# Two-layer masked attention: layer 1's weighing with the rows as stationary operand, fp32 weights in place, groups of 2048

### Which function is being tuned?

```python
def _L0_gnn_ref(inlayer, inlayer2, adj_mat, W1, w2, b2, w3, b3):
    in_fts = jnp.einsum('ne,he->nh', inlayer2, W1)
    logits = adj_mat * ((in_fts @ w2 + b2)[:, None] + (in_fts @ w3 + b3)[None, :])
    bias_mat = -1e9 * (1.0 - (adj_mat > 0))
    return jax.nn.softmax(leaky_relu(logits, 0.01) + bias_mat, axis=1) @ inlayer

def _L1_gnn_ref(x, adj, beta):
    norm2 = jnp.linalg.norm(x, axis=1, keepdims=True)
    cos = beta[0] * (x @ x.T) / (norm2 @ norm2.T + 1e-07)
    return jax.nn.softmax(cos + (1.0 - adj) * -1e9, axis=1) @ x

x = _layernorm(x + _L0_gnn_ref(x, ..., adj, ...))
x = _layernorm(x + _L1_gnn_ref(x, adj, beta))
```

### Which lines change?

In layer 1 a group has four tiles (2048 weights per partition) instead of two. The rows `mov` become stationary, high half and low half apart, and the weights move past them in 512 columns, three matmuls per tile; the block's sums come out with features on the partitions and are turned back by four fp32 transposes. The upper halves move straight out of the fp32 ring (a step of two bf16 elements). ScalarE writes the exponential into that ring and VectorE masks it in place. The turning of the rows is done for four groups ahead of block 0 and for the others between the groups of block 0; the column totals are added up near the end of block 0. The loops over blocks and groups are written out. Feature 127 is subtracted from each row in place of the mean, which frees that column for the ones.

```diff
-GJ = 2
+GJ = 4
+GW = GJ * BLK
...
-MR = 4
-AHEAD = 4
-E0 = 12
+ER = 4
+LW = 3
+AHEAD = 3
+E0 = 13
...
-            ins = nc.vector.tensor_scalar(x1[:, i, :], y[:, i, :], mv[:, i, 0:1], rstd[:, i:i + 1],
+            ins = nc.vector.tensor_scalar(x1[:, i, :], y[:, i, :], y[:, i, D - 1:D], rstd[:, i:i + 1],
                                           ALU.subtract, ALU.mult)
...
+    def norm_d():
+        dve.wait_ge(s_rn, b + 1)
+        nc.vector.scalar_tensor_tensor(out=n2[:, :], in0=rnorm[:, :], scalar=XS, in1=rstd[:, :],
+                                       op0=ALU.mult, op1=ALU.mult).then_inc(s_step, 1)
...
         @block.tensor
...
+            def turn_rows(k):
+
+                pe.wait_ge(s_xn[k % LS], (k // LS + 1) * 16)
+                wait(pe, s_thi, k)
+                wait(pe, s_tlo, k)
                 for half in range(2):
...
+                    for i in range(GJ):
+                        mm = nc.tensor.matmul(turn[:, half, i * P:(i + 1) * P],
+                                              xn_in[:, k % LS * GJ + i, half * D:(half + 1) * D], ident16[:, :],
                                               start=True, stop=True, skip_group_check=True)
                 mm.then_inc(s_turn, 1)
...
+            def add_up():
+
+                for j in range(JT):
+                    for half in range(2):
+                        mm = nc.tensor.matmul(acc[:, 1, 0:1], mov[:, j, half, :], ones[:, :],
+                                              start=(j == 0 and half == 0), stop=(j == JT - 1 and half == 1),
+                                              skip_group_check=True)
+                mm.then_inc(s_cs, 1)
...
+                for part in range(2):
+                    wait(pe, s_exps, 2 * (b * NG + g) + part - 1)
+                    for j in range(2):
+                        jt = g * GJ + part * 2 + j
+                        for m, (left, right) in enumerate(((0, 0), (0, 1), (1, 0))):
+                            mm = nc.tensor.matmul(scores[:, part, j, :], xnt[:, left, jt * P:(jt + 1) * P],
+                                                  xnt[:, right, b * BLK:(b + 1) * BLK], start=(m == 0), stop=(m == 2))
+                    mm.then_inc(s_scores, 1)
...
-                    for j in range(GJ):
-                        at = 2 * (((q % MR) * GJ + j) * BLK + i * P)
-                        nc.tensor.matmul(acc[:, i, 0:M1N], wts_hi[:, at + 1:at + 2 * P:2],
-                                         mov[:, g * GJ + j, ONE:M1], start=False, stop=False, skip_group_check=True)
-                        mm = nc.tensor.matmul(acc[:, i, 0:XA], low[:, q % MR, j, i * P:(i + 1) * P],
-                                              mov[:, g * GJ + j, ONE:LO], start=False, stop=False, skip_group_check=True)
...
+                pe.wait_ge(s_low, n + 1)
                 for j in range(GJ):
...
+                    jt = g * GJ + j
+                    at = 2 * ((n % ER * GJ + j) * BLK)
+                    tall = wts_hi[:, at + 1:at + 2 * BLK:2]
+                    short = low[:, n % LW, j * BLK:(j + 1) * BLK]
+                    first, last = g == 0 and j == 0, g == NG - 1 and j == GJ - 1
+                    for m, (half, weights) in enumerate(((0, tall), (1, tall), (0, short))):
+                        mm = nc.tensor.matmul(acc[:, b % 2, :], mov[:, jt, half, :], weights,
+                                              start=(first and m == 0), stop=(last and m == 2), skip_group_check=True)
+                mm.then_inc(s_used, 1)
+
+            def turn_back(b):
+
+                pe.wait_ge(s_out, b + 1)
+                wait(pe, s_step, (b - 1) * E1 + 2)
                 for i in range(TB):
...
+                    mm = nc.tensor.transpose(back[:, i, :], turned[:, i * P:(i + 1) * P], ident[:, :])
+                mm.then_inc(s_back, 1)
+
+            pe.wait_ge(s_one, 1)
+            for k in range(AHEAD + 1):
+                turn_rows(k)
             for g in range(AHEAD):
...
+                make_scores(0, g)
+            for n in range(NB * NG):
+                b, g = n // NG, n % NG
+                weigh(b, g)
+                if b == 0 and g + AHEAD + 1 < NG:
+                    turn_rows(g + AHEAD + 1)
+                if b == 0 and g == NG - 3:
+                    pe.wait_ge(s_mov[LOADS - 1], 16)
+                    add_up()
+                if b and g == 2:
+                    turn_back(b - 1)
+                if n + AHEAD < NB * NG:
+                    make_scores((n + AHEAD) // NG, (n + AHEAD) % NG)
+            turn_back(NB - 1)
 
         @block.scalar
         def _(act):
...
+            def make_exps(n):
+
+                wait(act, s_used, n - ER + 1)
+                for part in range(2):
+                    act.wait_ge(s_scores, 2 * n + part + 1)
+                    at = (n % ER * 2 + part) * 2 * BLK
+                    nc.scalar.activation(wts[:, at:at + 2 * BLK], scores[:, part, :, :].rearrange("p j i -> p (j i)"),
+                                         ACT.Exp, bias=beta_shift[:, 0:1],
+                                         scale=beta_scale[:, 0:1]).then_inc(s_exps, 1)
+
+            def take_sums(b):
+
+                act.wait_ge(s_used, (b + 1) * NG)
...
+                wait(act, s_back, b)
+                nc.scalar.activation(turned, acc[:, b % 2, :], ACT.Identity, bias=tiny[:, 0:1]).then_inc(s_out, 1)
...
         @block.vector
...
+            for step in x1_steps(nc, dve, f, NB - 1):
+                step()
...
+            for k in range(AHEAD + 1):
+                keep_turned(k)
...
+            def make_weights(n):
+                m = n % CG * GW
+                at = n % ER * GW
+                dve.wait_ge(s_exps, 2 * n + 2)
+                if n % CG == 0:
+                    dve.wait_ge(s_mask, n // CG + 1)
+
+                rows = wts[:, at:at + GW].rearrange("p (j h r) -> p j h r", j=GJ, h=2)
+                nc.vector.tensor_tensor(rows, rows, mask8[:, m:m + GW].rearrange("p (j r h) -> p j h r", j=GJ, h=2),
                                         ALU.mult).then_inc(s_wts, 1)
...
+            def make_low(n):
+                at = n % ER * GW
+                dve.wait_ge(s_wts, n + 1)
+
+                wait(dve, s_used, n - LW + 1)
+                nc.vector.tensor_tensor(low[:, n % LW, :], wts[:, at:at + GW], wts_hi[:, 2 * at + 1:2 * (at + GW):2],
+                                        ALU.subtract).then_inc(s_low, 1)
...
+            for n in range(NB * NG):
+                b, g = n // NG, n % NG
+                if g % CG == 0:
+                    spread(b, g // CG)
+                make_weights(n)
+                if g % CG:
+                    make_low(n - 1)
+                if g % CG == CG - 1:
+                    make_low(n)
+                if b == 0 and AHEAD < g + 2 < NG and g >= 2:
+                    keep_turned(g + 2)
+                if b == 0 and g == NG - 1:
+                    keep_totals()
+                if b:
+                    for step in finish(b - 1).get(g, ()):
+                        step()
```

More of the change, by code:

```diff
@@ L606, in norm_c @@
             .then_inc(s_step, 1)
+    def norm_d():
+        dve.wait_ge(s_rn, b + 1)
+        nc.vector.scalar_tensor_tensor(out=n2[:, :], in0=rnorm[:, :], scalar=XS, in1=rstd[:, :],
+                                       op0=ALU.mult, op1=ALU.mult).then_inc(s_step, 1)
     def normed_rows():
-        dve.wait_ge(s_rn, b + 1)
+        dve.wait_ge(s_step, base + 10)
         for i in range(TB):
-            ins = nc.vector.tensor_scalar(y[:, i, :], x1[:, i, :], rnorm[:, i:i + 1], XS,
-                                          ALU.mult, ALU.mult)
+            ins = nc.vector.tensor_scalar(y[:, i, :], y[:, i, :], mv[:, i, 0:1], n2[:, i:i + 1],
+                                          ALU.subtract, ALU.mult)
         ins.then_inc(s_step, 1)
@@ L616, in x1_low @@
         dve.wait_ge(s_hi, b * 2 + 1)
[L617 removed]
+        nc.vector.tensor_tensor(x1_out[:, :, 3 * D:4 * D - 1], x1[:, :, 0:D - 1], x1_out[:, :, 2 * D:3 * D - 1],
                                 ALU.subtract).then_inc(s_step, 1)
@@ L623, in xn_low @@
                                 ALU.subtract).then_inc(s_step, 1)
-    return (invert, residual, statistics, moments, variance, scale_rows, norm_a, norm_b, norm_c, normed_rows,
+    return (invert, residual, statistics, moments, variance, scale_rows, norm_a, norm_b, norm_c, norm_d, normed_rows,
             x1_low, xn_low)
@@ L631, in x1_high @@
     act.wait_ge(f["s_step"], b * E0 + 6)
-    nc.scalar.activation(f["x1_out"][:, :, 2 * D:3 * D], f["x1"], ACT.Copy).then_inc(f["s_hi"], 1)
+    nc.scalar.activation(f["x1_out"][:, :, 2 * D:3 * D - 1], f["x1"][:, :, 0:D - 1], ACT.Copy).then_inc(f["s_hi"], 1)
 def xn_high(nc, act, f, b):
-    act.wait_ge(f["s_step"], b * E0 + 10)
+    act.wait_ge(f["s_step"], b * E0 + 11)
     nc.scalar.activation(f["x1_out"][:, :, 4 * D:5 * D], f["y"][:, :, :], ACT.Copy).then_inc(f["s_hi"], 1)
@@ L870, in block_masks @@
                         step()
```

(258 more changed lines are left out.)

14 lines of the change are left out of this document (1 added, 13 removed).

### What did one profiled run look like?

One profiled execution on the slowest core, in us unless ns is written; L12 is line 12 of the kernel. 1 busy time (PEld: TensorE's weight loads), 2 busy tenths in 40 slices (PEclk: granted clock), 3 DMA queues, 4 the chain that ended last, 5 costly groups with the idle time before them and its releaser, 6 DMA issues.

```text
span 2560.0 us, 54636 instructions
## 1 busy us (share of the span) xinstructions
PE 2463.4 (96%) x20063; PEld 1534.9 (60%) x20190; DVE 2343.2 (92%) x4181; ACT 1439.1 (56%) x1953; POOL 145.7 (6%) x69
## 2 busy tenths in 40 slices
PE   6699999999999999979999999999999999999998
PEld 6555555555555555546666666666666666666665
DVE  6889999998998999968999999999999999999998
ACT  2677777777777777744444444444444444444444
POOL 1000000000000000000000000000000000000000
PEclk9999999999999999999999999999999999999999
DMA  7588888888888888850000000000000000000000
GB/s 241 182 272 286 287 288 287 286 284 285 285 287 286 287 288 285 281 159 22 5 4 8 8 4 4 8 4 8 4 8 4 8 4 8 4 4 8 8 4 9
DMA packets 192130, 320.42 MB, mean 125 GB/s; under 512 B 6374, under 2 KB 55846, under 8 KB 192038
## 3 DMA queue, kind: packets, MB, share of 16 engines
q1 hardware_dynamic: 188710, 306.44, 35.8%
q0 software_dynamic: 3328, 12.58, 1.5%
HBM read 302.19 MB, written 16.81 MB: 125 GB/s over the span
## 4 chain that ended last, share of the span: by engine, by line
issue 56%; DVE 0%; POOL 0%; ACT 0%; POOLq 0%; ACTq 0%
POOL rstd L1119 0%; ACT result L1097 0%; POOLq L1117 0%; DVE y L581 0%; POOL rstd L644 0%; DVE stats L545 0%; ACTq L885 0%; DVE mv L553 0%; DVE inv L574 0%; DVE ident L1123 0%; DVE ve L558 0%; DVE shift L1208 0%; DVE y L579 0%; POOL rnorm L646 0%; DVE ones L1124 0%
## 5 line engine op out<-in xcount | busy, mean ns | idle before, releaser
L1077 ACT ACTIVATE exps<-scores,beta_shift,beta_scale 128x1024 f32<-128x1024 f32 x512 | 615.8, 1205 | 706.7 <-PE scores L1014 629.3
L786 ACT ACTIVATE upper<-f_row,f2big 128x512 bf16<-128x512 f32 x1024 | 655.1, 710 | 281.2 <-PE acc L748 277.4
L1031 PE MATMUL acc<-mov,wts 128*128 128x257 f16 (+1 forms) x4096 | 749.6, 275 | 5.9 <-DVE low L1175 4.5
L1014 PE MATMUL scores<-xnt 128*128 (+1 forms) x3072 | 746.7, 379 | 0.0
L1033 PE MATMUL acc<-mov,low 128*128 128x129 f16 (+1 forms) x4096 | 719.5, 222 | 0.0
L1167 DVE TENSOR_TENSOR wts<-exps,mask 128x1024 f32<-128x1024 f32 x512 | 619.1, 1220 | 41.6 <-ACT exps L1077 36.1
L1175 DVE TENSOR_TENSOR low<-wts 128x1024 bf16<-128x1024 f32 x512 | 618.4, 1218 | 0.0
L748 PE MATMUL acc<-upper,xw 128*128 128x512 bf16 x1922 | 582.6, 379 | 33.6 <-DVE lower L842 25.5
L748 PE MATMUL acc<-lower,xw 128*128 128x512 bf16 x2047 | 609.9, 379 | 0.1
L1031 PEld LDWEIGHTS acc<-mov,wts 128*128 128x128 bf16 x4096 | 404.7, 99 | 131.7 <-issue 33.2
L1033 PEld LDWEIGHTS acc<-mov,low 128*128 128x128 bf16 x4096 | 405.2, 99 | 54.6
(11 more groups left out here) (121 smaller groups left out, 751.3 us busy)
## 6 DMA issues: line engine op xcount, KB each, us to landing
stage<-in_adj SPq DMA_DIRECT2D x256, 1024.0 KB, 5.4
x_scratch<-x_flat SPq DMA_DIRECT2D x16, 768.0 KB, 6.6
space<-in_L_gnn_inlayer POOLq DMA_DIRECT2D x8, 1024.0 KB, 11.0
f_row<-f_scratch SPq DMA_DIRECT2D x16, 256.0 KB, 5.3
x_blk<-in_x SPq DMA_DIRECT2D x16, 256.0 KB, 5.4
wts<-x_scratch SPq DMA_DIRECT2D x8, 512.0 KB, 6.7
mov<-x_scratch SPq DMA_DIRECT2D x8, 512.0 KB, 7.1
x_blk<-x_scratch SPq DMA_DIRECT2D x16, 256.0 KB, 2.8
```

Source lines behind the costliest of these rows:

```text
L786: ins = nc.scalar.activation(upper[:, g % UR, j * BLK:(j + 1) * BLK], f1_row[:, par, :], ACT.Relu, bias=f2big[:, jt:jt + 1], scale=BIG)
L1014: mm = nc.tensor.matmul(scores[:, slot, j, :], xnt[:, left, ds((g * GJ + j) * P, P)], xnt[:, right, ds(b * BLK, BLK)], start=(m == 0), sto ...
L1031: nc.tensor.matmul(acc[:, i, 0:M1N], wts_hi[:, at + 1:at + 2 * P:2], mov[:, g * GJ + j, ONE:M1], start=False, stop=False, skip_group_check ...
L1077: nc.scalar.activation(exps[:, g % 2, :], scores[:, g % 2, :, :].rearrange("p j i -> p (j i)"), ACT.Exp, bias=beta_shift[:, 0:1], scale=be ...
```

### What were the times without the change?

| | |
|---|---|
| median of 3 runs | 2564.18 us (2559.95 to 2567.14) |
| profiled execution, its own time | 2561.77 us |
| span of its profile | 2560.0 us |
| busy over the span: PE, PEld, DVE, ACT | 96%, 60%, 92%, 56% |
| TensorE weight load of `wts` halves (every second bf16), L1031 | mean 99 ns |
| TensorE weight load of `low` (contiguous bf16), L1033 | mean 99 ns |

### What was predicted before the run?

TensorE was taken to set layer 1's pace, with VectorE just under it. Terms -48 -14 +14 +4 and a few us lost to VectorE made about -45 us: 2518 us, range 2494 to 2552.

### Faster or slower?

Slower: a run takes 2.2% more time than it did.

The changed kernel took 2619.42 us (median of 4 runs, 2617.75 to 2621.0) against 2564.28 us of the kernel before: ratio 1.0216, 95% interval 1.0199 to 1.0234. It is slower by 2.2%, where 2518 us was forecast.

The account below looks back on a forecast made before the run.

Parts of the forecast that it names:

- VectorE must keep up: Layer 1 blocks: VectorE, busy 83.6 us a block before, falls to about 80 us, just under TensorE's about 83.7 us.
- a little may leak: Layer 1 blocks: with VectorE just under TensorE, a few us of the total gain are lost to VectorE.
- -48: Layer 1 on TensorE: a block falls from 86.9 to about 83.7 us, 3.2 less; fifteen blocks give 48 us.
- -14: Start: only four groups turned first, so the first exponential moves from 1159.5 to near 1145 us, 14 us saved.
- +14: Block 0: twelve turnings and 128 one-column totals return to TensorE, about 14 us with stalls.
- +4 us: End: grows some 4 us by the transposes and by wider last weights.
- TensorE's own work: Layer 1 block: 64 tiles x 6 matmuls take 82.6 us, four fp32 transposes about 1 us; about 83.7 us.
- The feared half rate: Weighing's upper halves: stepped moving operand streams at half rate, 2x0.215 us more on 1024 tiles, about 2960 us; slower 0.10.

### Why was the prediction wrong?

**What decided.** The changed kernel is 2.2% slower because its lead of three groups (TensorE makes the scores of a group three groups ahead of its weighing) leaves a ring of dependences of 11.26 us per two groups, where TensorE has 10.53 us of work. The ring: weighing of group n, scores of n+3, their exponentials, the mask product of n+3, and only behind it, since VectorE makes the low halves one group late, the low halves of n+2, which the weighing of n+2 waits for. With the lead raised to four groups the kernel took 2520.6 us, and with the low halves made at once, at a lead of three, 2521.2 us. Either way 98 to 99 us go, a block of 512 rows takes 84.54 us instead of 90.50, and TensorE is busy 400 of 400 us inside layer 1. In the kernel before, cutting the lead from four to three cost 336 us.

**The step that failed.** It was "VectorE must keep up", judged by totals: about 80 us of VectorE's work in a block against 83.7 of TensorE's, so "a little may leak". The sum put this leak at nothing: its other terms (-48, -14, +14 and +4 us) already make -44, and -45 was taken. Measured, the wait cost 6.0 us a block. The totals were about right (VectorE is busy 380 of 400 us, some 80 us a block, with the lead of four), but they say only that the engines could keep pace, not that the results of one reach the other in time. The step left out the way round: a lead of L groups, with the low halves one group late, lets the chain from one weighing to the one it releases span L-1 groups. The change lengthened every link of that chain by doubling the group, and cut L-1 from three to two. The durations for this check stood in the profile of the kernel before: at a lead of three, two groups must hold weighing and scores (24 matmuls of 0.215 us), the last exponential (1.25 us), product and low halves (four 1024-wide operations of 1.22 us). By estimate that makes 11.3 us, and TensorE's 48 matmuls for two groups take 10.3.

**TensorE's own work: direction right, size a little off.** The forecast was 83.7 us a block, from 384 matmuls of 0.215 us and about 1 us of transposes; with the wait gone it is 84.54, against 86.92 before. So the restructuring itself gives 2.4 us a block, not 3.2. The missing part goes with the matmuls that read the upper halves at a step of two elements: when they read the contiguous tile of the low halves instead, a block took 83.3 us and the kernel 19.8 us less. That the step and not the other tile does it is likely, but was not tried alone.

**The feared half rate did not come.** The rival was that the stepped moving operand streams at half rate and the time is near 2960 us. Weighing a group took 2.67 us with eight stepped matmuls of twelve and 2.59 us with none, so one with the step costs about 0.01 us more than 0.2155, not twice as much. The Trainium skill's SBUF — State Buffer, in its note on SBUF cachelines in the section on the DMA port swizzle, has it that bf16 may be strided by up to eight elements for free. The traces agree that there is no half rate; the 4 to 5% more on the stepped matmuls is small, but not nothing.

**The start was right, and block 0 took it back.** Turning the rows of four groups only ahead of block 0 was to bring the first exponential forward, and the twelve other turnings and the column totals were to give that back in block 0 (14 us), with 4 us more at the end. The first exponential was forecast near 1145 us and came at 1143.5, 16 us earlier than before. Block 0 and the end then cost 25 us more than before. With the lead of four the same sum is +6 us (span 2518.7 - 2560.0 = -41.3, of which the start, with the first exponential at 1145.56 us, gives -14.0 and fourteen blocks -33.3). So most of these 25 us, some 19, go with the longer lead as well. What is left is less than was forecast. With the lead of four a group of block 0 that has a turning takes 5.70 us (nine from 1164.50 to 1215.83 us below), against 5.26 us elsewhere, by estimate some 5 us for the eleven; the column totals take 3.3 us:

```profile
1164.50 0.61 PE L984 MATMUL turn<-ident,xn_rows 128*128 128x128 f16 x8
...
1215.83 0.61 PE L984 MATMUL turn<-ident,xn_rows 128*128 128x128 f16 x8
...
1232.05 3.34 PE L993 MATMUL acc<-ones,mov 128*128 128x1 f16 x128
```

**By luck only** does the predicted 2518 us agree with the 2520.6 us of the kernel with a lead of four: the forecast had the pitch 0.8 us a block too low, some 11 us in fourteen blocks, and block 0 and the end some 9 us too dear (18 us forecast, less 3.2 of the fifteenth block, against 6).

### What carries over to other kernels?

Busy totals say whether engines can keep pace; whether they do is decided by the rings of dependences. A ring is a chain of steps in which each engine waits for another and the last step releases the first of a later group. For each one, add up the latencies once round and divide by the groups that the lead lets it span, and compare that with the busiest engine's time for one group. Whoever doubles a group lengthens nearly every link, so a lead may not shrink in groups just because it grew in tiles (here from four groups of two tiles to three of four); and an operation put one group late to hide an engine's own latency takes one group off the lead. When work shrinks on every engine and the time grows, look in the waits for a ring in which each engine waits for the next.

### What was not expected of the hardware?

The 512-column matmuls that read every second bf16 of an fp32 tile as moving operand take 4 to 5% longer (0.01 us of 0.2155) than with a contiguous bf16 tile, although as a weight load the same step showed no cost (99 ns with it and without). Step and tile were not tried apart.

GpSimd's power of 128x4 took 5.32 us in fifteen of the sixteen blocks of the kernel before, and 1.01 us in the last one, in the changed kernel and in the kernel before with a lead of three. Mean VectorE load does not explain it: VectorE was busy 385 of 400 us where the power took 5.32, and 387 in the changed kernel with the low halves made at once, where it took 1.01. The traces show what does go with it, the VectorE operation that was running when the power began. In the kernel before, the first power began at 1278.83 us. A mask product had begun 0.18 us ahead, and low halves and products followed without a gap; the power ended only 0.87 us after the last of them, and VectorE waited 0.90 us for it:

```profile
1278.65 1.22 DVE L1167 TENSOR_TENSOR wts<-exps,mask 128x1024 f32<-128x1024 f32 x1
...
1282.06 1.22 DVE L1175 TENSOR_TENSOR low<-wts 128x1024 bf16<-128x1024 f32 x1
1284.18 0.16 DVE L1208 SCALAR_TENSOR_TENSOR shift<-mv,rstd 128x4 f32<-128x4 f32 x1 [0.90 <-POOL rstd L1119]
```

With a lead of three, VectorE stood idle for a moment and its next product began 0.12 us behind the power, which took 1.01 us:

```profile
1309.77 1.01 POOL L1119 TENSOR_TENSOR rstd<-ve,mhalf 128x4 f32<-128x4 f32 x1 [173.18 <-DVE ve L558]
1309.89 1.23 DVE L1167 TENSOR_TENSOR wts<-exps,mask 128x1024 f32<-128x1024 f32 x1 [0.20 <-ACT exps L1077]
```

In the changed kernel the power of a block runs beside the spreading of the mask, which reads one tile (1292.72 and 1292.55 us in its timeline), and takes 1.01 us. That the products hold the power up is read from these coincidences; no run changed the order alone.
